# Query squares after the key scaling in two rounds of a Perceiver attention, and the next attention's first rows and first key block moved before the last norm

**Profiler page.** The page is one execution under the profiler, slowest core; times in us unless marked ns, Lnnn a source line. Parts: engine busy times, 40 slices in busy tenths (PEclk is TensorE's granted clock), DMA queues, the critical chain, the costliest instruction groups (busy, mean ns, idle before and its releaser), DMA issues.

```text
span 1506.1 us, 28464 instructions
## 1 busy us (share of the span) xinstructions
PE 1332.3 (88%) x10892; PEld 881.5 (59%) x10892; DVE 1095.9 (73%) x3289; ACT 749.6 (50%) x1422; POOL 340.0 (23%) x282
## 2 busy tenths in 40 slices
PE   4789988897998998889898999989899899888987
PEld 3456745565665664456565575546566567445755
DVE  3556977877667696687775787778676669778774
ACT  0155635664344653575434553566543555357642
POOL 1021210540131220162003032044112112115300
PEclk7799999999999999999999998999999999999999
DMA  9000000000000000000000000000000000000000
GB/s 355 23 1 1 1 1 1 2 2 18 1 8 2 1 1 2 1 1 2 18 1 8 2 1 1 2 0 2 17 2 8 2 1 1 2 1 1 2 1 8
DMA packets 15095, 18.94 MB, mean 13 GB/s; under 512 B 2777, under 2 KB 13673, under 8 KB 14445
## 3 DMA queue, kind: packets, MB, share of 16 engines
q1 hardware_dynamic: 14960, 17.13, 3.4%
HBM read 16.08 MB, written 1.05 MB: 11 GB/s over the span
## 4 chain that ended last, share of the span: by engine, by line
PE 54%; DVE 28%; issue 6%; ACT 6%; POOL 2%; DVEq 0%; POOLq 0%; ACTq 0%
PE bank L1054 8%; PE bank L1065 6%; PE bank L1493 4%; PE bank L1498 4%; PE bank L1287 4%; DVE work L651 3%; DVE small L650 3%; DVE small L657 3%; PE bank L862 2%; PE bank L1486 2%; PE bank L1529 2%; PE bank L502 2%; PE bank L1916 2%; PE bank L1901 2%; PE bank L1572 2%
## 5 line engine op out<-in xcount | busy, mean ns | idle before, releaser
L267 POOL TENSOR_TENSOR root<-variance,minus_half 128x2 f32<-128x2 f32 (+1 forms) x72 | 55.2, 767 | 619.1 <-DVE variance L284 392.5
L1109 ACT ACTIVATE work<-bank,w_f 128x512 f32<-128x512 f32 x128 | 87.9, 687 | 92.2 <-PE bank L1054 91.9
L1065 PEld LDWEIGHTS bank<-w_f1d,work 128*128 128x128 f32 x1024 | 119.1, 192 | 13.4 <-issue 13.4
L1667 ACT ACTIVATE work<-work,small 128x128 f32<-128x128 f32 x256 | 78.3, 388 | 84.8 <-DVE small L1794 84.8
L1054 PE MATMUL bank<-xnT,w_f 128*128 128x512 f32 x256 | 120.2, 616 | 0.0
L1065 PE MATMUL bank<-w_f1d,work 128*128 128x129 f32 x1024 | 119.9, 275 | 0.0
L1725 POOL TENSOR_TENSOR small<-small 128x16 f32<-128x16 f32 x32 | 92.9, 2902 | 106.3 <-DVE small L1753 104.6
L1752 DVE TENSOR_REDUCE small<-work 128x16 f32<-128x1024 f32 x48 | 58.4, 1217 | 42.6 <-ACT work L1631 40.9
L650 DVE TENSOR_REDUCE small<-bank 128x8 f32<-128x512 f32 x96 | 65.7, 684 | 31.2 <-PE bank L510 30.9
L1493 PE MATMUL bank<-w_x,cxT 128*128 128x512 f32 x128 | 63.9, 622 | 21.9 <-DVE work L1766 17.1
L1498 PEld LDWEIGHTS bank<-consts,work 128*128 128x128 f32 x576 | 64.2, 140 | 29.2 <-issue 16.8
(11 more groups left out here) (290 smaller groups left out, 3145.6 us busy)
## 6 DMA issues: line engine op xcount, KB each, us to landing
w_f<-in_f_dram SPq DMA_DIRECT2D x1, 2616.0 KB
w_f<-in_f_dram SPq DMA_DIRECT2D x1, 2180.0 KB, 25.7
w_x<-in_x_dram SPq DMA_DIRECT2D x1, 2115.0 KB
w_l<-in_l_dram SPq DMA_DIRECT2D x1, 2088.5 KB, 21.1
w_f1d<-in_f1d_dram SPq DMA_DIRECT2D x4, 512.0 KB
work<-in_x_dram SPq DMA_DIRECT2D x4, 256.0 KB, 3.6
work<-in_ctx_dram SPq DMA_DIRECT2D x4, 256.0 KB, 3.9
out_dram<-x SPq DMA_DIRECT2D x4, 256.0 KB, 2.3
```

The source lines that it names most:

```text
L1065: pe.matmul(z_of(e, t)[:, 0:129], hT[e % 2][:, c, t * P:(t + 1) * P], w_f1d[:, c, e, :], start=(c == 0), stop=(c == 3))
L1109: act.activation(hT[e % 2][:, c, :], banks[n % 3][:, :], ACT.Relu, bias=k_f1["b1"][:, n:n + 1]).then_inc(hT_ready, 1)
L1667: ins = act.activation(s_sb[b % 2][:, c * P:(c + 1) * P], s_sb[b % 2][:, c * P:(c + 1) * P], ACT.Exp, bias=negmax[b % 2][:, c:c + 1])
```

**Starting point.**

| what | before |
|---|---|
| median of 3 runs | 1508.92 us (1506.22 to 1510.54) |
| the profiled execution's own time | 1507.92 us |
| its span, first to last instruction | 1506.1 us |
| mean granted TensorE clock | 0.974 |
| busy, share of the span: PE, DVE, ACT, POOL | 88%, 73%, 50%, 23% |
| shares of the chain that ended last: PE, DVE, issue, ACT, POOL | 54%, 28%, 6%, 6%, 2% |

**Reference program.**

```python
def _L3_xattn_ref(x, latents, mask, ...):          # x: the context; latents: layernorm of the rows
    xn = layernorm(x, ln_x_g, ln_x_b)
    ln = layernorm(latents, ln_l_g, ln_l_b)
    q = (ln @ Wq).reshape(b, m, h, d).transpose(0, 2, 1, 3)
    kv = jnp.concatenate([xn @ Wkv, ln @ Wkv], axis=1)
    kv = kv.reshape(b, n + m, 2, h, d)
    k = kv[:, :, 0].transpose(0, 2, 1, 3)
    v = kv[:, :, 1].transpose(0, 2, 1, 3)
    qn = rmsnorm(q, qn_g) * scale
    kn = rmsnorm(k, kn_g)
    sim = jnp.einsum('bhid,bhjd->bhij', qn, kn)
    ...                                             # mask, softmax
    out = jnp.einsum('bhij,bhjd->bhid', attn, v)
    return out.transpose(0, 2, 1, 3).reshape(b, m, h * d) @ Wout + bout

x = x + jnp.tanh(g_xattn[3]) * _L3_xattn_ref(ctx_1024, _layernorm(x, axis=-1), mask, ...)
x = x + jnp.tanh(g_ffn[3]) * _L3_ffn_ref(_layernorm(x, axis=-1), ...)   # attention first, then experts
```

**Change tried.** In rounds 1 and 3 of the Perceiver, `sum_queries` of VectorE stands behind the scaling of the next keys and the taking of the values instead of ahead of them, and GpSimd takes the roots of one more round of keys before it scales queries 2 and 3. The second half of the latents is copied from xnT in SBUF instead of being worked out a second time from PSUM, and TensorE waits for it only at the fifth keys. At the end TensorE turns the next attention's first pair of rows, and runs one 256-column matmul beside it, ahead of the last `turn_o` and the last projection; ScalarE takes the turned rows there too. The last norm's final step (waiting for the root, scaling the rows) moves into the next stage on VectorE, behind the first `key_blocks`.

```diff
@@ -344,11 +344,11 @@
             act.activation(small[:, 960:961], ones[:, 0:1], function)
-        def keep_clock(pe, bank, n):
+        def keep_clock(pe, bank, n, columns=512):
             for _ in range(n):
-                pe.matmul(bank[:, :], ident, w_x1[:, 0:512], start=True, stop=True)
+                pe.matmul(bank[:, 0:columns], ident, w_x1[:, 0:columns], start=True, stop=True)
         def turn_pairs(pe, prev, turn, rows):
@@ -468,6 +468,8 @@
         kv1 = KeysValues(k_x1, cT, k_x1["bk"], ahead, 1)
         kv2 = KeysValues(k_x2, cT, None, due, 1)
         kv3 = KeysValues(k_a3, xnT, k_a3["bk"], due, 2)
+
+        last_rows = []
         def attention(prev, turn_no, after, w, kv, kv_waits, q_bias, neg, finish, into=None):
@@ -563,7 +565,8 @@
                             wait_for(pe, signal)
                     wait_for(pe, prev.bank0)
                     keep_clock(pe, banks[1], FILL_BEFORE_ROWS[turn_no])
-                    turn_pair(pe, turn_no, xn, 0, banks[0])
+                    if not here:
+                        turn_pair(pe, turn_no, xn, 0, banks[0])
                     if kv is kv1:
                         pe.wait_ge(weights_loaded, due(weights_loaded, 16 * 4))
                     queries(0)
@@ -602,7 +605,8 @@
                 def _(act):
                     for pair in range(2):
                         own = slice(2 * P * pair, 2 * P * pair + 2 * P)
-                        take_pair(act, turn_no, pair, banks[7 * pair])
+                        if pair == 1 or not here:
+                            take_pair(act, turn_no, pair, banks[7 * pair])
                         act.wait_ge(q_done, due(q_done, pair + 1))
                         act.activation(qT[:, own], banks[4][:, own], ACT.Identity, scale=HD ** -0.5,
                                        bias=0.0 if q_bias is None else q_bias).then_inc(q_ready, 1)
@@ -635,6 +639,7 @@
                     if here:
                         dve.wait_ge(kv.k_ready, due(kv.k_ready, 1))
                         kv.key_blocks(dve, 0)
+                        run(last_rows.pop())
                         kv.key_blocks(dve, 1)
                         for t in range(2):
                             kv.place_values(dve, t, banks[6])
@@ -1487,6 +1492,8 @@
                                       k_x3["wkv"][:, 1024 + 512 * j:1536 + 512 * j], start=True, stop=True).then_inc(v_done, 1)
                     def keys(b):
+                        if b == 4:
+                            pe.wait_ge(latents_ready, due(latents_ready, 2))
                         for j in range(2):
                             if b >= 1:
                                 pe.wait_ge(k_normed, due(k_normed, 2 * b - 1 + j))
@@ -1583,7 +1590,6 @@
                     wait_for(pe, prev.all_used)
                     turn_pair(pe, turn_no, xn, 1, banks[6])
                     pe.wait_ge(rowsT_ready, due(rowsT_ready, 2 * turn_no + 2))
-                    pe.wait_ge(latents_ready, due(latents_ready, 2))
                     queries(1)
                     turn_queries(0)
                     turn_keys(0)
@@ -1601,6 +1607,10 @@
                             turn_queries((i + 1) // 2)
                         if i in (4, 6, 7):
                             project((i - 3) // 2, i)
+                        if i == n:
+                            pe.wait_ge(k_normed, due(k_normed, 2 * n))
+                            turn_pair(pe, turn_no + 1, xn, 0, banks[0])
+                            keep_clock(pe, banks[1], 1, 256)
                         if i >= 1:
                             turn_o(i - 1)
                         if i + 2 < n:
@@ -1620,8 +1630,14 @@
                         half = banks[6 * pair][:, 0:2 * P]
                         act.activation(xnT[:, pair * 2 * P:(pair + 1) * 2 * P], half, ACT.Identity,
                                        bias=k_x3["llb"], scale=k_x3["llg"]).then_inc(rowsT_ready, 1)
-                        act.activation(cxT[:, 4 * pair:4 * pair + 4, 1, :], half.rearrange("p (b s) -> p b s", s=SEQ),
-                                       ACT.Identity, bias=k_x3["llb"], scale=k_x3["llg"]).then_inc(latents_ready, 1)
+                        latents = cxT[:, 4 * pair:4 * pair + 4, 1, :]
+                        if pair == 0:
+                            act.activation(latents, half.rearrange("p (b s) -> p b s", s=SEQ), ACT.Identity,
+                                           bias=k_x3["llb"], scale=k_x3["llg"]).then_inc(latents_ready, 1)
+                        else:
+                            act.wait_ge(rowsT_ready, due(rowsT_ready, 2 * turn_no + 2))
+                            act.copy(latents, xnT[:, 2 * P:4 * P].rearrange("p (b s) -> p b s", s=SEQ))\
+                                .then_inc(latents_ready, 1)
                     def square_keys(b):
                         if b >= 1:
@@ -1698,6 +1714,8 @@
                             take_queries(i // 2 + 2)
                         if i % 2 == 1 and (i + 1) // 2 < TILES:
                             place_queries((i + 1) // 2)
+                        if i == n:
+                            take_pair(act, turn_no + 1, 0, banks[0])
                         if i >= 1:
                             take_o(i - 1)
                         if i + 2 < n:
@@ -1735,11 +1753,12 @@
                     root_keys(1)
                     scale_queries(1)
                     root_keys(2)
+                    root_keys(3)
                     scale_queries(2)
-                    root_keys(3)
                     root_keys(4)
+                    root_keys(5)
                     scale_queries(3)
-                    for b in range(5, n):
+                    for b in range(6, n):
                         root_keys(b)
                     for pair in range(2):
                         give_root(pool, 2)
@@ -1827,8 +1846,8 @@
                             mask_and_max(i)
                         if i >= 1:
                             divide(i - 1)
-                        if i in (0, 1, 3):
-                            sum_queries((i + 3) // 2).then_inc(q_summed, 1)
+                        if i == 0:
+                            sum_queries(1).then_inc(q_summed, 1)
                         if i + 1 < n:
                             dve.wait_ge(k_rooted, due(k_rooted, i + 2))
                             scale_keys(i + 1, 0)
@@ -1836,13 +1855,20 @@
                                 take((i - 4) // 2)
                             scale_keys(i + 1, 1)
                             take_values(i + 1)
+                        if i in (1, 3):
+                            sum_queries((i + 3) // 2).then_inc(q_summed, 1)
                         if i == 0:
                             link(dve.tensor_tensor(x[:, :, :], x[:, :, :],
                                                    bout3[:, :].unsqueeze(1).to_broadcast([P, TILES, D]), ALU.add))
                         if i in (7, 8):
                             take(i - 5)
                             dve.wait_ge(taken, due(taken, 2 * i - 12))
-                            run(after(dve, link, i - 7))
+                            rows = after(dve, link, i - 7)
+                            if i == 7:
+                                run(rows)
+                            else:
+                                some(rows, 3)
+                                last_rows.append(rows)
                 ends.append(Ends((k_normed, 16), (taken, 4)))
             stage("latents:2 plink:4 ones_set:1 q_done:8 q_copied:8 q_sq:8 q_summed:4 q_normed:8 q_turned:8 q_ready:8 "
                   "k_done:16 k_sq:16 k_summed:8 k_rooted:8 k_normed:16 k_turned:16 kT_ready:16 v_done:16 v_ready:16 "
```

**After the run.** Change in run time: -0.39%.

| what | before | after |
|---|---|---|
| median of 20 runs | 1506.17 us | 1500.30 us |
| ratio, 95% interval | 1 | 0.9961 [0.9946, 0.9975] |
| the profiled execution's own time | 1507.92 us | 1503.03 us |
| its span | 1506.1 us | 1501.2 us |
| mean granted TensorE clock | 0.974 | 0.975 |

What follows compares the result with a forecast made beforehand. Bounds: the Perceiver's rounds, with the chain over VectorE into TensorE's keys, and the seam, with VectorE almost never idle. Terms 2.5 + 2.5 + 1, about 6 us faster, gave 1503 us, range 1497.5 to 1507.5.

Steps and rivals of the forecast that it cites:

- The sum of query squares stood on the chain with 1.14 us in each of two rounds: Perceiver rounds 1 and 3: removing the sum seems worth about 9 us, not expected, since ScalarE becomes the limit.
- The size of that term: Perceiver rounds 1 and 3: scores start only some 0.3 us sooner, 0.6 us a block, about 2.5 us in all.
- The step on the seam: Seam: first key block fills VectorE's 0.81 us root wait; pair ends 0.6 us earlier a block, some 2.5 us in all.
- The early turn of the rows: Seam: turn (0.63 us) and copy, some 0.9 us together, leave the way to the first keys.
- The clock term: Last projection, second block, 3.11 us against 2.05: added matmuls may keep TensorE's clock up, worth 1 us.
- The feared fall of the clock in the shifted rounds: Rounds 1 and 3: gaps on TensorE lower the clock, 2 us a block, about 1511 us; no separate chance given.

**Why the prediction was right, and where its terms were off.**

The forecast was about 6 us faster, by three terms: 2.5 us in the Perceiver's rounds, 2.5 at the seam to the next attention, 1 from TensorE's clock. The median fell by 5.9 us, from 1506.17 to 1500.30 us, ratio 0.9961 [0.9946, 0.9975]. The direction and the main mechanism were right; that the total fits is luck. In the profiled executions the terms measured 4.07, 0.45 and 2.08 us, two too small and one too large, and differences that nobody forecast took 1.7 us back, so 4.9 us are left between these two executions. The time itself, 1503 us, is 2.7 us too high, since it was counted down from a median of three runs, 1508.92 us, where 20 runs gave 1506.17.

**The main cause is the move of the query squares behind the key scaling.** The kernel before with this move alone, and GpSimd's roots ahead of it, took 1499.33 against 1506.19 us, ratio 0.9957 [0.9941, 0.9974], as much as the whole change. In every block of the four kernels that have it and nothing more in the rounds, the stretch from the first to the eighth score maximum (VectorE takes one in each of the eight rounds) is 66.93 to 66.96 us instead of 67.97: 1.01 us, all of it in rounds 1 and 3, 4.07 us over the four blocks of the kernel after.

**The sum of query squares stood on the chain with 1.14 us in each of two rounds, and the prediction did not take that for the gain.** This step was right: ScalarE runs beside the chain and became the limit. It was shown by moving only ScalarE's output copy behind the key copies in these two rounds: they fell by a further 0.48 to 0.49 us each, and TensorE's and VectorE's work was the same.

**The size of that term failed: 0.3 us a round was forecast, 0.50 came.** The step went by ScalarE's printed idle time, 0.20 us before the second key square, and allowed little more. But where an instruction follows at once, it starts ahead of the printed end of the one before: two squares of 0.60 us each take 1.08 us in a row, and the key copies start 0.97 us behind the first. Each wait costs its idle time and this overlap of about 0.1 us. Read from start to start (output copy to first square to key copies) the same stretch fell from 0.64 + 1.30 to 0.47 + 0.97 us: 0.07 and 0.20 us of idle time, and 0.10 and 0.13 us of overlap. The Trainium skill, "ScalarE: Activation LUTs", section "What ACT_TABLE_LOAD costs", says that activations back to back overlap by about 93 ns; the two squares here overlap by 0.12 us, close to it.

**The step on the seam failed: 0.6 us a block was forecast for filling VectorE's 0.81 us wait for GpSimd's root with the first key block (VectorE's masking of the next attention's keys); 0.11 us came.** The step took the root's 0.70 us as fixed. Beside the key block it took 1.71 to 1.72 us in all four blocks, and ended 0.55 us after the key block did; VectorE then waited 0.59 us again. With the last norm ended ahead of the key blocks and the rows still turned early, the root was back at 0.70 us, and the second key block ended 15.70 instead of 15.60 us after the eighth score maximum. The Trainium skill, "SBUF — State Buffer", section "Who interferes with whom", says that a VectorE instruction with two SBUF inputs and a GpSimd instruction that reads SBUF exclude each other: the second is blocked until the first ends. The key block has two such inputs, and the trace agrees: the root's 0.70 us became 1.71, and the key block kept its 1.22. The early turn of the rows, counted as 0.9 us on the way to the first keys, did bring them 0.95 us earlier, but by itself nothing to the key blocks' end at the full clock.

**The clock term was right in kind and too small: 1 us was forecast, 2.08 us was measured in the profiled executions.** Two of four last projections before ran partly at the lower clock (granted 0.62 and 0.63), 3.11 and 3.07 instead of 2.05 us, not one. Over the profiled kernels without the early turn of rows it was 4 of 8 blocks; with the turn, 0 of 20, and 4 of these 20 had no added matmul beside it. So the turn within TensorE's pause goes with the clock staying up there; that it suffices without the matmul rests on four blocks of one execution. The timed runs don't resolve this part: the seam's changes without the move of the query squares gave a ratio of 0.9989 [0.9972, 1.0007].

**The feared fall of the clock in the shifted rounds did not come.** The rounds' stretch has a granted clock of 1.00 before and after. The clock did fall later, in the attention behind the seam: its granted clock over the four blocks was 0.86, 0.92, 0.92 and 0.92 after, 1.00, 0.92, 1.00 and 0.92 before. That cost 1.24 us in the first block and nothing in the others. Such falls came in 14 of 20 blocks with the early turn and in 4 of 8 without it, so it is open whether the change has a part in them.

**What to carry to other kernels.**

What an instruction on the chain is worth is bounded by the next engine behind it: follow that engine from start to start through the same round, and count a wait as its idle time and the lost overlap. Before an engine's wait for another is filled with work, ask whether the work and the awaited instruction can run side by side at all. If a pause must stand on TensorE, early work of the next stage can go there: here the clock stayed up with it in 20 of 20 blocks, 4 of them without an added matmul.

**What the runs showed of the hardware.**

GpSimd's root of 128x2 numbers took 0.69 to 0.70 us alone and 1.71 to 1.72 us beside a VectorE product of two SBUF tensors of 1.22 us that had started 0.06 to 0.07 us ahead of it. It ended 0.55 to 0.56 us behind the product in all four blocks, which fits a wait for the product's end; the two started so nearly alike each time that no run here shows another offset. VectorE's product kept its time, 1.22 us against half of 2.36.

The clock of TensorE fell at only some passes of the same instructions: with pauses of 1.15 and 0.68 us ahead of it, the same last projection took 2.05 us at a granted clock of 1.00 in four of eight blocks, and 2.98 to 3.52 us at 0.54 to 0.65, partly at the lower level, in the others.
